# A graph network with LSTM windows and attention on eight cores: parts 1 and 3 of x and the second layer's constants loaded from ScalarE's queue

## The chip, the cores and the metric

The kernel runs on all eight cores of one Trainium2 chip, each on its own 16 of the 128 batches; the cores exchange nothing. The metric is the device time of the slowest core in microseconds, the median of several runs.

## The reference

The input x has 128 batches of 128 positions with 128 features, adj is a 128 x 128 matrix that all batches share. Two blocks follow one another, each with its input added and a layernorm behind it:

```
h = relu(adj @ (x  @ Wg0 + bg0))            # first graph layer
h = relu(adj @ (h  @ Wg1 + bg1))            # second graph layer
for p in 1..4:                               # windows of p positions
    h[:, last position of each window] = LSTM_p(window)   # p steps, gates i f g o
x = layernorm(x + h)
attn = softmax(mask(x Wq (x Wk)^T * scale + adj * alpha))
r = (attn @ (x Wv)) Wo + bo + x
r = r + gamma * (adj @ r - r) * is_parent
x = layernorm(x + r)
```

## The kernel before

Each core keeps x transposed (features on partitions), 16 batches side by side. The graph layers run in five groups of batches, GRAPH = [(0, 2), (2, 4), (4, 8), (8, 12), (12, 16)] (stages XW, z1, AGG1, g1 for the first layer, HW, z2, AGG2, h2, l2 for the second), the LSTMs in steps per window length and group (IH and HH products, gates G, cell C, output H), and the attention in eight groups of two batches. The LSTM products are made in parts: a weight is split into a rounded part (whi, ScalarE) and the rest (wlo, GpSimd or VectorE), and the products of the parts are added up.

The order of the work on TensorE, VectorE, ScalarE and GpSimd is written out in four lists, PE_ORDER, DVE_ORDER, ACT_ORDER and POOL_ORDER; an entry such as z1:2 is stage z1 of group 2. An engine takes its list strictly in that order, and each entry waits for semaphores. The beginnings of three lists, which the change concerns:

```
PE_ORDER:  XW:0 XW:1 AGG1:0 AGG1:1 XW:2 HW:0 HW:1 AGG1:2 AGG2:1 AGG2:0 XW:3 XW:4 HW:2 AGG1:3 IHo:0 IRo:0 ...
DVE_ORDER: z1:0 z1:1 gb:0 z1:2 z2:0 z2:1 l2:1 l2:0 z1:3 z1:4 z2:2 wlo:4 l2:2 ...
ACT_ORDER: g1:0 g1:1 g1:2 h2:1 h2:0 whi:0 whi:1 whi:2 whi:3 g1:3 Go:0 whi:4 ...
```

The loads are of these sizes on each core: five parts of the transposed x, one for each group of GRAPH (part 0 with the weight Wg0 192 KB, part 1 128 KB, parts 2 to 4 256 KB each); "first" (bg0 and the transposed adj, 128 KB); "second" (Wg1 and bg1, 128 KB); "columns" (the LSTM's gate biases and a few others, one column each, 18 KB); four LSTM input weights wih and three hidden weights whh, 256 KB each; "third" (constants of the attention, 576 KB); and x itself, 1024 KB. Two queues issue them, in program order: SP (SyncE) in the block from L409 on, and ScalarE's own queue at the head of its block (L499). On SP they are parts 0, 1, 2 (load_xT, L425), "second" (L429), parts 3, 4, wih 1, wih 2, whh 2, wih 3, whh 3, wih 4, whh 4 (load_weights, L419), "third" (L436) and x (L437); on ScalarE "first" (L502) and "columns" (L503). None of them waits for anything before it is issued.

Who waits for them: XW:n for part n; AGG1 and z1 (L626) once for "first"; HW and z2 (also L626) once for "second"; whi for its weight; and gb:0, the third entry of VectorE, for the columns. gb:0 adds the two biases and scales them (L579 bias_sum, L581, L583 gate_bias); the gates of the LSTM on ScalarE wait for it, Go:0 the first. VectorE's z1 adds bg0 to XW's product and writes projected, which AGG1 multiplies with adj; ScalarE's g1 is the relu of that, h1T. TensorE begins with eight matmuls on zeros. All matmuls but those of the few special stages are recorded at L728.

Of the kernel before, what the change touches and what calls it, by code (L numbers as in the profile page):

```python
# [14 lines left out]
NB_ALL, T, D = 128, 128, 128  # L15
# [28 lines left out]
X_PARTS = GRAPH  # L44
# [132 lines left out]
def graph_resnorm_kernel(nc, x, weight_x_t, first, second, third, columns, wih_t, whh_t, out):  # L177
    with ExitStack() as ctx:
        def sb(name, cols, dt=F32):
            return ctx.enter_context(nc.sbuf_tensor(name, [128, cols], dt))  # L180

        def sem(name):
            return ctx.enter_context(nc.semaphore(name))

        def bat(ap, b):
            return ap[:, b * 128:(b + 1) * 128]

        def cols(tile, group):

            return tile[:, group[0] * 128:group[1] * 128]  # L190
# [8 lines left out]
        def f32(ap):  # L199
# [7 lines left out]
        second_sb = sb("second_sb", len(SECOND) * 128)  # L207
# [24 lines left out]
        weight_xT_sb = sb("weight_xT_sb", D + GW)  # L232
# [35 lines left out]
        xT_loaded = [sem(f"xT_loaded{i}") for i in range(len(X_PARTS))]  # L268
        x_loaded = sem("x_loaded")
        first_loaded, second_loaded, third_loaded, columns_loaded = (  # L270
            sem(f"{n}_loaded") for n in ("first", "second", "third", "columns"))
# [4 lines left out]
        def nth(stage, *numbers):  # L276

            return max(TURNS[stage].index(n) for n in numbers) + 1

        def opens(stage, n):  # L280


            return TURNS[stage][0] == n
# [11 lines left out]
        def by(stage, n):  # L295

            return next(part for part in parts_of(stage) if n in TURNS.get(part, ()))

        def side(stage, n):

            if stage in ("FOLD", "MT"):
                return bank[bank_of[stage, n]]
            a, b = (GRAPH if stage in ("XW", "AGG1", "HW", "AGG2") else ATTEND)[n]
            if stage in ("VAL", "AV"):
                return bank[bank_of[stage, n]][:, 0:(b - a) * 129].rearrange("p (b c) -> p b c", c=129)
            return bank[bank_of[stage, n]][:, 0:(b - a) * 128]
# [4 lines left out]
        def by_value(group, first, last):  # L311

            return value[:, group[0] * VW:group[1] * VW].rearrange("p (b c) -> p b c", c=VW)[:, :, first:last]
# [13 lines left out]
        def by_position(tile, group):  # L327

            half = group[0] // HALF
            first = group[0] - half * HALF  # L330
            return tile[:, half * HALF * T:(half + 1) * HALF * T].rearrange("h (t b) -> h t b", b=HALF)[
                :, :, first:first + group[1] - group[0]]

        def graph_state(n):

            return side("AGG2", n).rearrange("h (t b) -> h t b", b=GRAPH[n][1] - GRAPH[n][0])
# [19 lines left out]
        def cell_tanh(k):  # L356

            return gate_tile(k, GG)

        def cell_of(k):  # L360
            return at_group(cell, k)
# [53 lines left out]
        @block.sync  # L415
        def _(sp):
            def load_weights(loaded, dst, src, p, first_p):
                part = slice((p - first_p) * 512, (p - first_p + 1) * 512)
                sp.dma_start(dst[:, part], src[:, part]).then_inc(loaded[p - first_p], 16)  # L419

            def load_xT(i):

                a, b = X_PARTS[i]
                part = slice(D + a * T if i else 0, D + b * T)
                sp.dma_start(weight_xT_sb[:, part], weight_x_t[:, part]).then_inc(xT_loaded[i], 16)  # L425

            for i in range(3):
                load_xT(i)
            sp.dma_start(second_sb[:], second).then_inc(second_loaded, 16)  # L429
            for i in range(3, len(X_PARTS)):  # L430
                load_xT(i)
            load_weights(ih_loaded, raw_ih, wih_t, 1, 1)
            for p in range(2, MAX_SKIP + 1):
                load_weights(ih_loaded, raw_ih, wih_t, p, 1)
                load_weights(hh_loaded, raw_hh, whh_t, p, 2)
            sp.dma_start(third_sb[:], third).then_inc(third_loaded, 16)  # L436
            sp.dma_start(x_sb[:], x).then_inc(x_loaded, 16)  # L437

            for g in TURNS["rs2"]:

                sp.wait_ge(done[by("nm2", g)], nth(by("nm2", g), g))
                sp.dma_start(cols(out, ATTEND[g]), cols(y2, ATTEND[g])).then_inc(out_stored[g], 16)
            for g in range(len(ATTEND)):
                sp.wait_ge(out_stored[g], 16)
# [54 lines left out]
        @block.scalar  # L499
        def _(act):  # L500

            act.dma_start(first_sb[:], first).then_inc(first_loaded, 16)  # L502
            act.dma_start(columns_sb[:], columns).then_inc(columns_loaded, 16)  # L503

            def copy(dst, src, **kw):
                return act.activation(dst, src, ACT.Copy, **kw)  # L506

            def run(stage, n):
                if stage == "whi":
                    loaded, raw, parts, a, b = WEIGHTS[n]  # L510
                    act.wait_ge(loaded, 16)
                    return copy(parts[0][:, a:b], raw[:, a:b])
                if stage == "va":
                    act.wait_ge(done["VAL"], nth("VAL", n))
                    return copy(by_value(ATTEND[n], 0, 129), side("VAL", n))
                if stage in ("xt", "at"):
                    product, dst = {"xt": ("XT", x1T), "at": ("AT", attnT)}[stage]
                    act.wait_ge(done[product], nth(product, n))
                    return copy(cols(dst, ATTEND[n]), side(product, n))
                if stage in ("g1", "h2"):  # L520
                    product, dst = {"g1": ("AGG1", h1T), "h2": ("AGG2", state[0])}[stage]
                    act.wait_ge(done[product], nth(product, n))
                    if stage == "h2":
                        return act.activation(by_position(dst, GRAPH[n]), graph_state(n), ACT.Relu)  # L524
                    return act.activation(cols(dst, GRAPH[n]), side(product, n), ACT.Relu)
                if stage == "kq":
                    act.wait_ge(done["KQ"], nth("KQ", n))
                    if opens("kq", n):
                        act.wait_ge(done["mt"], nth("mt", 0))
                    return act.activation(cols(query, ATTEND[n]), side("KQ", n), ACT.Identity, bias=key_bias)  # L530
                if stage in ("nm1", "nm2"):

                    which = int(stage[2]) - 1
                    tile = (x1, y2)[which]
                    act.wait_ge(done[f"rs{stage[2]}"], nth(f"rs{stage[2]}", n))
                    for b in range(*ATTEND[n]):
                        ins = act.activation(bat(tile, b), bat(tile, b), ACT.Identity, bias=shift[which][:, b:b + 1],
                                             scale=rstd[which][:, b:b + 1])
                    return ins
                if stage == "ex":  # L540
                    act.wait_ge(done["mx"], nth("mx", n))
                    for b in range(*ATTEND[n]):
                        ins = act.activation(bat(score, b), bat(score, b), ACT.Exp, bias=exp_bias[:, b:b + 1],
                                             scale=-1.0)
                    return ins

                act.wait_ge(done["C"], nth("C", n))
                return act.activation(cell_tanh(n), cell_of(n), ACT.Tanh, scale=0.5)  # L548

            first_gate = next(job for job in POSITION if job[0] in GATE_STAGES)  # L550
            for stage, n in jobs(ACT_ORDER):
                if stage not in GATE_STAGES:
                    run(stage, n).then_inc(done[f"{stage}_ACT" if stage in SHARED else stage], 1)
                    continue

                p, gate = LSTM[n][0], GATE_STAGES.index(stage)
                w = (p - 1) * 4 + gate
                if (stage, n) == first_gate:
                    act.wait_ge(done["gb"], nth("gb", 0))
                act.wait_ge(done[GATE_PRODUCTS[gate]], nth(GATE_PRODUCTS[gate], n))  # L560
                act.activation(gate_tile(n, gate), gate_psum(n, gate), ACT.Tanh,  # L561
                               bias=gate_bias[:, w:w + 1],
                               scale=(1.0 if gate == GG else 0.5) * (1.0 if p == 1 else 0.5)
                               ).then_inc(done[stage], 1)
# [410 lines left out]
```

## Time and profile before

| | us |
|---|---|
| median of 3 runs | 121.28 (121.21 to 121.87) |
| profiled execution | 121.85 |
| its span, slowest core (5) | 120.1 |
| spans of the cores | 119.0 to 120.1 |
| PE busy | 108.1 (90%) |
| DVE busy | 96.2 (80%) |
| ACT busy | 81.2 (68%) |
| POOL busy | 30.7 (26%) |

The span goes from the first to the last instruction of a core; what the time has beyond it lies around the instructions. PE is TensorE, DVE VectorE, ACT ScalarE, POOL GpSimd; SPq and ACTq are the queues from which loads are issued. The profile's DMA row is full from about 2 to 20 us, in which nearly all of the 4.87 MB that a core reads arrive; after that only results are written, at the end.

### The profile page before, as it was taken

The numbers are of one execution on the slowest core, as the hardware profiler recorded it, in microseconds if no ns is written. First come the engines' busy times: TensorE is split into PE (matmuls) and PEld (weight loads), VectorE is DVE, ScalarE is ACT, GpSimd is POOL, SyncE is SP. The second block draws the span as 40 slices with busy tenths as digits, with TensorE's granted clock in tenths as the row PEclk, the third lists the DMA queues.
The fourth block names the chain that finished last, engine by engine and source line by source line (L and its number), as shares of the span: only waits on it lengthen the run. The fifth ranks groups of instructions, "written<-read, shape, count | busy, mean of one in ns | idle before, by whom it ended". The sixth has DMA issues, their size and how long they took to land.

```text
span 120.1 us, 2275 instructions; the slowest of 8 cores (119.0 to 120.1 us)
## 1 busy us (share of the span) xinstructions
PE 108.1 (90%) x703; PEld 95.1 (79%) x703; DVE 96.2 (80%) x329; ACT 81.2 (68%) x184; POOL 30.7 (26%) x56
## 2 busy tenths in 40 slices
PE   6999996999999999999999999999689999997600
PEld 2689974988887888999999999998669989884300
DVE  0355409999899995998998987889979999999840
ACT  4025399679866748758767948656788999895050
POOL 0000497000000000000000000001689757385761
PEclk9999999999999999999999999999999999999855
DMA  3998996000000000000000000000000000103112
GB/s 88 214 230 179 352 342 215 8 0 0 0 3 8 0 0 0 0 0 0 5 0 0 0 0 5 0 0 0 0 5 3 0 0 3 50 2 134 44 44 87
DMA packets 3612, 6.07 MB, mean 51 GB/s; under 512 B 528, under 2 KB 2064, under 8 KB 3472
## 3 DMA queue, kind: packets, MB, share of 16 engines
q1 hardware_dynamic: 3312, 5.77, 17.2%
q10 hardware_dynamic: 288, 0.15, 0.4%
q8 instruction: 6, 0.10, 0.4%
q14 instruction: 6, 0.05, 0.2%
HBM read 4.87 MB, written 1.05 MB: 49 GB/s over the span
## 4 chain that ended last, share of the span: by engine, by line
PE 55%; DVE 21%; DMA 8%; SPq 4%; ACT 4%; issue 3%; POOL 2%; POOLq 0%; DVEq 0%
PE bank L728 54%; DMA x<-wih_t 8%; DVE stats L396 3%; DVE h1T L716 3%; DVE h1T L695 2%; DVE exp_bias L705 2%; SPq L419 2%; DVE x L683 2%; DVE y L720 2%; SPq L425 2%; ACT gate L561 2%; DVE moments L399 1%; DVE whh_lo L665 1%; POOL rstd L482 1%; DVE x_sb L671 1%
## 5 line engine op out<-in xcount | busy, mean ns | idle before, releaser
L561 ACT ACTIVATE gate<-bank,gate_bias 128x256 f32<-128x256 f32 (+2 forms) x78 | 39.7, 565 | 14.7 <-PE bank L728 14.3
L482 POOL TENSOR_TENSOR rstd<-rstd,neg_half 128x2 f32<-128x2 f32 x16 | 11.3, 710 | 70.9 <-DVE rstd L404 70.9
L728 PE MATMUL bank<-state_hi,wih_hi 128*128 128x256 f32 (+2 forms) x78 | 26.0, 336 | 0.8 <-ACT state_hi L524 0.8
L728 PE MATMUL bank<-state_hi,wih_lo 128*128 128x256 f32 (+2 forms) x78 | 25.5, 330 | 0.0
L728 PE MATMUL bank<-state_lo,wih_hi 128*128 128x256 f32 (+2 forms) x78 | 23.9, 335 | 0.3 <-DVE state_lo L631 0.3
L728 PEld LDWEIGHTS bank<-state_hi,wih_hi 128*128 128x128 f32 x78 | 14.7, 188 | 2.6 <-issue 1.4
L728 PE MATMUL bank<-hidden_hi,whh_hi 128*128 128x256 f32 (+2 forms) x48 | 15.1, 324 | 0.9 <-DVE hidden_hi L659 0.9
L728 PEld LDWEIGHTS bank<-state_lo,wih_hi 128*128 128x128 f32 x78 | 14.1, 189 | 1.9 <-DVE state_lo L631 0.8
L728 PEld LDWEIGHTS bank<-state_hi,wih_lo 128*128 128x128 f32 x78 | 14.7, 188 | 0.9
L728 PE MATMUL bank<-hidden_hi,whh_lo 128*128 128x256 f32 (+2 forms) x48 | 14.5, 312 | 0.0
L728 PE MATMUL bank<-hidden_lo,whh_hi 128*128 128x256 f32 (+2 forms) x48 | 12.8, 318 | 0.0
L548 ACT ACTIVATE gate<-cell 128x512 f32<-128x512 f32 (+2 forms) x22 | 11.1, 516 | 2.3 <-DVE cell L651 1.9
L728 PEld LDWEIGHTS bank<-hidden_hi,whh_hi 128*128 128x128 f32 x48 | 9.0, 188 | 1.7 <-issue 1.1
L728 PEld LDWEIGHTS bank<-hidden_hi,whh_lo 128*128 128x128 f32 x48 | 9.0, 188 | 0.2
L457 POOL TENSOR_TENSOR wih_lo<-x,wih_hi 128x512 fp32r<-128x512 f32 x4 | 5.5, 1391 | 12.8 <-ACT wih_hi L506 12.8
L728 PEld LDWEIGHTS bank<-hidden_lo,whh_hi 128*128 128x128 f32 x48 | 8.3, 188 | 0.6 <-DVE hidden_lo L376 0.2
L728 PE MATMUL bank<-first_sb,projected 128*128 128x128 f32 x64 | 8.2, 277 | 0.1
L728 PEld LDWEIGHTS bank<-first_sb,projected 128*128 128x128 f32 x64 | 7.9, 191 | 0.5 <-DVE projected L626 0.3
L626 DVE TENSOR_TENSOR projected<-bank,first_sb 128x512 f32<-128x512 f32 (+1 forms) x5 | 2.9, 585 | 5.2 <-PE bank L728 5.2
L646 DVE SCALAR_TENSOR_TENSOR cell<-gate 128x512 f32<-128x512 f32 (+2 forms) x10 | 5.9, 598 | 1.5 <-ACT gate L561 1.3
L637 DVE SCALAR_TENSOR_TENSOR gate<-gate 128x256 f32<-128x256 f32 (+2 forms) x12 | 6.0, 497 | 1.3 <-ACT gate L561 1.2
L659 DVE SCALAR_TENSOR_TENSOR hidden_hi<-gate 128x256 fp32r<-128x256 f32 (+2 forms) x12 | 5.9, 492 | 1.0 <-ACT gate L548 0.8
(92 smaller groups left out, 225.3 us busy)
## 6 DMA issues: line engine op xcount, KB each, us to landing
x<-wih_t SPq DMA_DIRECT2D x4, 256.0 KB, 8.9
x_sb<-x SPq DMA_DIRECT2D x1, 1024.0 KB, 10.6
out<-y SPq DMA_DIRECT2D x8, 128.0 KB, 1.8
weight_xT_sb<-weight_x_t SPq DMA_DIRECT2D x3, 256.0 KB, 6.8
attnT<-whh_t SPq DMA_DIRECT2D x3, 256.0 KB, 9.1
third_sb<-third SPq DMA_DIRECT2D x1, 576.0 KB, 8.2
weight_xT_sb<-weight_x_t SPq DMA_DIRECT2D x1, 192.0 KB, 3.2
first_sb<-first ACTq DMA_DIRECT2D x1, 128.0 KB, 3.5
```

Of the source, the lines that this page charges most:

```text
L396: ins = eng.bn_stats(stats[n][:, b * 6:b * 6 + 6], bat(tile, b))
L419: sp.dma_start(dst[:, part], src[:, part]).then_inc(loaded[p - first_p], 16)
L457: tt(parts[1][:, a:b], raw[:, a:b], f32(parts[0][:, a:b]), ALU.subtract).then_inc(done["wlo_POOL"], 1)
L482: ins = tt(columns_of, columns_of, neg_half[:, 0:b - a], ALU.pow)
L548: return act.activation(cell_tanh(n), cell_of(n), ACT.Tanh, scale=0.5)
L561: act.activation(gate_tile(n, gate), gate_psum(n, gate), ACT.Tanh, bias=gate_bias[:, w:w + 1], scale=(1.0 if gate == GG else 0.5) * (1.0 i ...
L626: return tt(by_batch(cols(dst, GRAPH[n])), by_batch(side(product, n)), spread(const[bias], GRAPH[n]), ALU.add)
L637: return stt(out=gate_tile(n, GI), in0=gate_tile(n, GI), scalar=1.0, in1=gate_tile(n, GG), op0=ALU.add, op1=ALU.mult)
L646: return stt(out=cell_of(n), in0=gate_tile(n, GI), scalar=1.0, in1=gate_tile(n, GG), op0=ALU.add, op1=ALU.mult)
L659: return stt(out=split_output(n)[0] if stage == "HI" else full_output(n), in0=gate_tile(n, GO), scalar=1.0, in1=cell_tanh(n), op0=ALU.add, ...
L716: ins = stt(out=bat(refined, b), in0=side("AV", n)[:, b - group[0], 0:128], scalar=exp_inv[:, b:b + 1], in1=bat(biased, b), op0=ALU.mult, ...
L728: return nc.tensor.matmul(dst, lhsT, rhs, start=start, stop=stop)
```

## The change

The parts of x with even numbers stay on SP, in their order, and the LSTM weights, "third" and x follow them as before. Parts 1 and 3 and "second" are issued by ScalarE, between "first" and "columns". ScalarE's queue then has "first", part 1, "second", part 3, "columns"; SP's has part 0, part 2, part 4, wih 1, wih 2, whh 2 and so on. Sizes, semaphores and waits stay as they are.

```diff
-            for i in range(3):
-                load_xT(i)
-            sp.dma_start(second_sb[:], second).then_inc(second_loaded, 16)
-            for i in range(3, len(X_PARTS)):
+
+            for i in range(0, len(X_PARTS), 2):
                 load_xT(i)
             load_weights(ih_loaded, raw_ih, wih_t, 1, 1)
...
             act.dma_start(first_sb[:], first).then_inc(first_loaded, 16)
+            for i in range(1, len(X_PARTS), 2):
+                a, b = X_PARTS[i]
+                part = slice(D + a * T, D + b * T)
+                act.dma_start(weight_xT_sb[:, part], weight_x_t[:, part]).then_inc(xT_loaded[i], 16)
+                if i == 1:
+                    act.dma_start(second_sb[:], second).then_inc(second_loaded, 16)
             act.dma_start(columns_sb[:], columns).then_inc(columns_loaded, 16)
```

## Rows read from the trace of the kernel before

**Rows 1.** Cores: span from first to last instruction, mean granted clock.

```profile
core 0: 119.2 us, clock 0.985
...
core 5: 120.1 us, clock 0.971
```

**Rows 2.** Stretches of core 5: length, busy time and count by engine, PEclk, DMA share, GB/s.

```profile
12.00:15.00 3.00, 3.00 (x26) 2.87 (x25) 1.48 (x3) 1.18 (x3) 1.42 (x2) 1.00 1.01 351
...
24.00:80.00 56.00, 56.00 (x351) 51.18 (x350) 50.23 (x111) 41.72 (x86) 0.00 (x0) 1.00 0.01 1
```

**Rows 3.** Waits of core 5, 0 to 21 us: total, times, longest.

```profile
ACT wih_hi L506 <- DMA x<-wih_t: 2.5, 2, 1.8
...
PE bank L728 <- ACT state_hi L524: 0.8, 1, 0.8
```

**Rows 4.** Chain of waits of core 5: start, length, what.

```profile
3.97 0.43 SPq L419
...
4.44 1.53 SPq L419
```

**Rows 5.** Timeline of core 5, ScalarE: start, length, engine, line, operation.

```profile
1.16 0.45 ACTq L503 DMA_DIRECT2D columns_sb<-columns  x1
1.65 1.28 ACT L525 ACT_TABLE_LOAD   x1 [1.65 <-PEq L966]
```

**Rows 6.** DMA issues, core 5, by issue (parts 1, columns, 3, 4, wih 2).

```profile
weight_xT_sb<-weight_x_t SPq DMA_DIRECT2D x1, 128.0 KB, 3.3
columns_sb<-columns ACTq DMA_DIRECT2D x1, 18.0 KB, 3.5
...
weight_xT_sb<-weight_x_t SPq DMA_DIRECT2D x1, 256.0 KB, 6.8
...
weight_xT_sb<-weight_x_t SPq DMA_DIRECT2D x1, 256.0 KB, 8.0
...
x<-wih_t SPq DMA_DIRECT2D x1, 256.0 KB, 10.1
```

**Rows 7.** The same of core 7, parts 1 and columns; last number: us to landing.

```profile
weight_xT_sb<-weight_x_t SPq DMA_DIRECT2D x1, 128.0 KB, 4.7
columns_sb<-columns ACTq DMA_DIRECT2D x1, 18.0 KB, 4.9
```

**Rows 8.** Timeline of core 0, ScalarE, whi:1; in brackets idle time before, releaser.

```profile
13.46 0.63 ACT L506 ACTIVATE wih_hi<-x 128x512 fp32r<-128x512 f32 x1 [1.12 <-DMA x<-wih_t]
```

**Rows 9.** Timeline of core 5, VectorE: first and last of gb:0, and z1:2.

```profile
5.66 0.16 DVE L579 TENSOR_TENSOR bias_sum<-columns_sb 128x16 f32<-128x16 f32 x1
...
6.06 0.17 DVE L583 COPY gate_bias<-bias_sum 128x4 f32<-128x4 f32 x1
...
7.43 0.69 DVE L626 TENSOR_TENSOR projected<-bank,first_sb 128x512 f32<-128x512 f32 x1 [1.20 <-PE bank L728]
```

**Rows 10.** Timeline of core 0: XW:0 and XW:1, XW:2, z1:2, AGG1:2 with AGG2.

```profile
4.56 1.88 PE L728 MATMUL bank<-weight_xT_sb 128*128 128x128 f32 x8
...
7.50 1.06 PE L728 MATMUL bank<-weight_xT_sb 128*128 128x128 f32 x8
...
8.60 0.69 DVE L626 TENSOR_TENSOR projected<-bank,first_sb 128x512 f32<-128x512 f32 x1 [1.20 <-PE bank L728]
...
9.34 2.05 PE L728 MATMUL bank<-first_sb,projected 128*128 128x128 f32 x16
```

**Rows 11.** Stretches of core 5 at its end (columns as in rows 2).

```profile
112.50:113.00 0.50, 0.00 (x0) 0.00 (x0) 0.50 (x5) 0.00 (x0) 0.09 (x1) 1.00 0.00 0
...
113.50:114.00 0.50, 0.50 (x2) 0.00 (x0) 0.22 (x2) 0.00 (x0) 0.42 (x2) 0.50 0.67 230
```

**Rows 12.** Timeline of core 5: TensorE's first matmuls, XW:0 and XW:1, g1:0.

```profile
1.17 3.21 PE L728 MATMUL bank<-zeros 128*128 128x512 bf16 x8 [1.17 <-DVE zeros L570]
...
4.22 1.05 PE L728 MATMUL bank<-weight_xT_sb 128*128 128x128 f32 x8
...
6.09 0.83 ACT L525 ACTIVATE h1T<-bank 128x256 f32<-128x256 f32 x2 [3.17 <-PE bank L728]
```

## The prediction, made before the changed kernel ran

> **What bounds the kernel now.** I read the cores first, then the stretches, then the start in order of time. The slowest core is 5 with a span of 120.1 us, and the median sort of core, 0, has 119.2 [rows 1]. From 24 to 80 us TensorE is busy for all 56 of 56 us [rows 2]: nothing in those stages absorbs a delay, so whatever the start loses is still lost at the end. Only before that does TensorE stand still, and there the loads set the time. On core 5 ScalarE, which converts the LSTM weights, waits 2.5 us for two weight loads, 1.8 us of it for one, and TensorE in turn 0.8 us for ScalarE's state_hi [rows 3]. So the start is a race between loads in order of need, and the question is what this change does to that order.
>
> **How two queues share.** Queue SP issues a load every 0.47 us (the eighth, wih 2, at 3.97), until the ninth, at 4.44, is held for 1.53 us [rows 4]; counted back, parts 3 and 4 of x go out at 2.56 and 3.03. ScalarE's queue issues at the same pace, the columns at 1.16 [rows 5], beside part 1 on SP. Of this second pair part 1, 128 KB, lands after 3.3 us and the bias columns, 18 KB, after 3.5 [rows 6]. On core 7 part 1 took 4.7 and the columns 4.9 [rows 7]; on each of the eight cores the columns landed 0.1 to 0.2 us after part 1, though they have a seventh of its bytes. So a load goes with the load of the same place in the other queue: the n-th of one lands with the n-th of the other, and small size buys nothing. This is the rule that I take for the changed order.
>
> By it the loads land in pairs: part 0 with "first"; part 2 with part 1; part 4 with "second"; wih 1 with part 3; wih 2 with the columns. Part 1 then has 704 KB ahead of or beside it where it had 466, "second" 1088 where it had 850, part 3 1600 where it had 1106; and the columns, which had 466, have 1874 KB. That is just the set which today is complete when wih 2 lands (five parts 1088, first and second 256, columns 18, two weights 512). So the columns should land when wih 2 lands now: on core 5 at 3.97 + 10.1 = 14.07 us [rows 4, 6], instead of 1.16 + 3.5 = 4.66 [rows 5, 6]. Core 0 began converting wih 2 at 13.46, out of a wait for its load [rows 8].
>
> **Who waits for the columns.** VectorE runs its list in order: z1:0, z1:1, gb:0, z1:2, z2:0. gb:0, three small operations, waits for columns_loaded; behind it stand z1:2, z2 and all else of VectorE. Now gb:0 runs from 5.66 to 6.23 on core 5 and VectorE then waits 1.20 us for TensorE until z1:2 begins at 7.43 [rows 9]. So the columns have cover until about 7.43 - 0.57 = 6.86; past this each microsecond delays z1:2, and with it AGG1:2, the matmul that reads it and behind which TensorE's list stands still (XW:3, XW:4 and HW:2 come after it). On core 0 z1:2 ends at 9.29 and AGG1:2 starts at 9.34 [rows 10].
>
> **The sum**, for core 5: columns 14.07; 0.05 to the start (the gap of [rows 10]); gb:0 0.57; z1:2 0.69 [rows 9]; 0.05; so AGG1:2 starts at 15.43. From there to the end core 0, which has no such wait on weights for its matmuls, needs 119.2 - 9.34 = 109.86 us [rows 1, 10]. Core 5's own remainder is longer by the weights that came late, and those will have landed by then, so I take core 0's: 15.43 + 109.86 = 125.3.
>
> **TensorE's pace after the hole.** "second" lands with part 4, at about what is now the 1088 KB place (part 3 has 1106: 2.56 + 6.8 = 9.4 [rows 6]); HW:0 and HW:1 are over about 1 us later, at some 10.5, and TensorE then has nothing for nearly 5 us. At the end of the kernel a pause does cost pace: the granted clock is 1.00 (2.4 GHz) between 112.5 and 113 us, where TensorE does nothing, and 0.50 (1.2 GHz) from 113.5 on [rows 11]. The start shows how long a slow pace lasts: on core 0 the eight matmuls of XW:0 and XW:1 take 1.88 us where eight of the same shape take 1.06 a little later [rows 10], so from the first matmul (1.17 here as on core 5 [rows 12]) to 6.44 it went slowly, 5.3 us; on core 5 the eight take 1.05 from 4.22 on [rows 12], so the slow stretch was at most 3.05 us from 1.17. At a loss of 1 - 1.06/1.88 = 0.44 that is 1.3 us (core 5) to 2.3 us (core 0), and 0 if the clock doesn't fall. I take 1.3, the row of the core that the sum is for. The span becomes 126.6.
>
> The profiled execution took 121.85 us, 1.75 above core 5's span, so 126.6 becomes 128.35. It lies 0.57 above the median of the runs (121.28), and I take that off as well: **127.8 us**.
>
> **What costs nothing.** ScalarE issues three loads more, 3 x 0.47 = 1.4 us; its table load moves from 1.65 to about 3.1 and is over by 4.4 [rows 5], and its first activation waits for TensorE until 6.09 on core 5 [rows 12]. If that cover were gone the cost would be 1.4 at most. Parts 1, 2 and 3 and "second" come later by up to some 2 us each, but all that they feed before AGG1:2 is done while VectorE waits for the columns; without that wait, a late part 1 (XW:1 reads it) or "second" would be next late, by about 1 us (850 KB to 1088). SP's queue is three loads shorter, so the weights are issued 1.4 us earlier, but they stand behind the same bytes; whatever comes early is covered, for ScalarE reaches the first weight only after g1:2, which needs AGG1:2. The third constants and x_sb keep their place by bytes.
>
> The Trainium skill ("DMA: Bandwidth & Descriptors", section "Issuing engines are not separate DMA queues") says that loads from several engines run on the same 16 DMA engines, and that only the sequencer's issue time is saved. By that alone the change saves three issues of SP, for which nothing waits, and the time stays at 121.3, as in the second rival. That loads of both queues run interleaved agrees with rows 6 and 7; the sentence leaves open that the order of landing changes with the queue, on which the sum rests.
>
> **The rivals.**
> 1. *Shares by bytes.* If the two queues get equal bytes rather than equal places, the 658 KB of ScalarE's queue are through when SP has moved its three parts (704 KB): the columns land with part 4, now 3.03 + 8.0 = 11.0 [rows 6]. AGG1:2 at 12.4, span 122.3, time 122.3 + 1.75 - 0.57 = **123.4**, 124.7 with the slow pace. If the loads also ran at 351 GB/s from 3 us on, as between 12 and 15 [rows 2], 1874 KB would have moved by some 7.7 and landed by 9.5: 122.0. For it: nothing in the pairs; against it: 18 KB that landed behind 128 KB. It bounds the wait from below.
> 2. *The columns come in time.* If ScalarE's queue is served ahead of SP's, its 658 KB land at about 5.9 us (part 1 has 466 KB and lands at 1.15 + 3.3 = 4.45, part 3 has 1106 and lands at 9.4; the place between by bytes), inside the cover: no step changes, **121.3**. Against it again [rows 7]: the columns were not served ahead of part 1.
> 3. *Faster.* SP's queue is the one that is held [rows 4]; with three loads off it and a second queue in flight the weights arrive sooner, the 2.5 us of waiting on ScalarE go [rows 3], and core 5 gains the 0.9 us that part it from core 0 [rows 1]: 121.28 - 0.9 = **120.4**. It decides only if the columns land before 6.9; later than that the gain is used up by the hole within a microsecond.
>
> **Chances.** Columns with wih 2: 0.64 (own range 125.5 to 129.6: the upper end has the slow pace at 2.3 instead of 1.3 and the profiled rather than the median execution). Shares by bytes, or faster loads under the first rule: 0.23, 122 to 125.5. In time: 0.07. Faster: 0.06. A measurement here tells 0.5%, 0.6 us, from no change. So slower by more than that 0.87, within 0.07, faster 0.06; the range 122.6 to 129.6 leaves out the two last cases and the rim of the others.
>
> **What would show it.** In the profile after: the columns' time to landing from 3.5 to about 11 us (issue at some 2.6); bias_sum starting near 12 to 14 us instead of 5.66 and as much as 9 us of VectorE idle ahead of it; TensorE's hole between HW:1 and AGG1:2; the next matmuls at the slow pace; ScalarE without a wait for wih. The rule of pairs is wrong if the columns land before wih 2 by more than a microsecond, and the whole prediction if bias_sum starts before 7 us.

## The result, and the profile after

The changed kernel takes 128.12 us (median of 6 runs, 127.31 to 128.91) against 121.29 for the kernel before in the same series: a ratio of 1.0543 [1.0509 to 1.0576], slower. (The ratios, here and below, leave out executions in which one die was disturbed or which took over 1.5% longer than the kernel's shortest, so a median and its ratio need not agree.) The profiled execution took 127.93 us, its slowest core 126.1, so 1.83 lies around the span.

The cores of the changed kernel, as [rows 1] of before:

```profile
core 0: 124.0 us, clock 0.977
core 1: 120.9 us, clock 0.991
...
core 3: 123.1 us, clock 0.984
...
core 7: 126.1 us, clock 0.955
```

Before, all eight lay within 1.1 us of one another. Now they lie 5.2 apart, and the slowest has the lowest clock. The pages show where (the granted clock in 40 slices, before and after, then the chain that ended last after the change, by line):

```profile
PEclk9999999999999999999999999999999999999855
...
PEclk9999559999999999999999999999999999999975
...
PE bank L732 60%; DMA columns_sb<-columns 8%; DVE stats L396 3%; DVE h1T L720 3%; DVE h1T L699 2%; DVE exp_bias L709 2%; DVE x L687 2%; DVE y L724 2%; DVE moments L399 1%; POOL rstd L480 1%; ACT gate L565 1%; DVE x_sb L675 1%; ACTq L504 1%; PE bank L741 1%; DVE rstd L404 1%
```

The clock is at 5 in slices five and six (12.6 to 18.9 us), and an 18-KB load now holds 8% of the chain, the share that the loads of wih held on the page before. The loads of core 7 that were issued in the first 3 us (KB each, median us from issue to landing; by start, part 1 goes out at 1.15, "second" at 1.63, part 3 at 2.11, the columns at 2.59):

```profile
weight_xT_sb<-weight_x_t ACTq DMA_DIRECT2D x1, 256.0 KB, 9.0
...
weight_xT_sb<-weight_x_t ACTq DMA_DIRECT2D x1, 128.0 KB, 4.2
second_sb<-second ACTq DMA_DIRECT2D x1, 128.0 KB, 6.9
columns_sb<-columns ACTq DMA_DIRECT2D x1, 18.0 KB, 10.7
```

And the load that SP issued beside the columns, wih 2 (the same view, 2.55 to 2.65 us):

```profile
x<-wih_t SPq DMA_DIRECT2D x1, 256.0 KB, 10.5
```

The columns need 10.7 us where they needed 3.5 and 4.9 [rows 6, 7], 0.2 more than the load of the same place in the other queue. What follows from it, in the timeline of core 7 (start, length, engine, line, operation, idle time before and its releaser):

```profile
3.07 1.28 ACT L529 ACT_TABLE_LOAD   x1 [3.07 <-issue]
...
8.68 1.13 PE L732 MATMUL bank<-second_sb,h1T 128*128 128x128 f32 x8 [0.34 <-DMA second_sb<-second]
...
13.29 0.18 DVE L583 TENSOR_TENSOR bias_sum<-columns_sb 128x16 f32<-128x16 f32 x1 [6.60 <-DMA columns_sb<-columns]
...
13.79 0.68 DVE L630 TENSOR_TENSOR projected<-bank,first_sb 128x512 f32<-128x512 f32 x1
...
14.52 3.78 PE L732 MATMUL bank<-first_sb,projected 128*128 128x128 f32 x16 [4.71 <-DVE projected L630]
```

bias_sum, the first operation of gb:0, began at 5.66 before [rows 9]; now it begins at 13.29 out of a wait of 6.60 us. z1:2 stands behind it, and AGG1:2 behind z1:2: it starts at 14.52 where core 0 had 9.34, and its sixteen matmuls take 3.78 us instead of 2.05 [rows 10]. The stretches of this core (busy time and count on PE, PEld, DVE, ACT, POOL, then the granted clock, the DMA share and GB/s):

```profile
12.00:12.50 0.50, 0.00 (x0) 0.00 (x0) 0.00 (x0) 0.00 (x0) 0.00 (x0) 0.97 1.06 370
14.50:15.00 0.50, 0.48 (x2) 0.48 (x3) 0.50 (x2) 0.00 (x0) 0.00 (x0) 0.50 1.13 382
19.00:19.50 0.50, 0.50 (x5) 0.50 (x5) 0.21 (x1) 0.50 (x2) 0.10 (x1) 0.71 0.12 49
19.50:20.00 0.50, 0.50 (x7) 0.50 (x6) 0.24 (x1) 0.50 (x2) 0.50 (x1) 1.00 0.04 16
```

TensorE has nothing to do around 12 us, and the clock goes to 0.50 (1.2 GHz); it is back at 1.00 (2.4 GHz) from 19.5. From 24 to 80 us TensorE of this core is busy for all of the 56 us, so nothing absorbs what was lost, as before [rows 2].

There is a second late load, on other cores. Core 3 got its columns at 11.0, yet AGG1:2 starts at 13.53 there (timeline of core 3, the same kernel):

```profile
7.57 1.22 PE L732 MATMUL bank<-weight_xT_sb 128*128 128x128 f32 x4 [1.94 <-DMA weight_xT_sb<-weight_x_t]
...
8.58 1.95 PE L732 MATMUL bank<-first_sb,projected 128*128 128x128 f32 x8
...
10.32 1.91 PE L732 MATMUL bank<-weight_xT_sb 128*128 128x128 f32 x8
...
11.02 0.18 DVE L583 TENSOR_TENSOR bias_sum<-columns_sb 128x16 f32<-128x16 f32 x1 [1.77 <-DMA columns_sb<-columns]
...
13.53 1.95 PE L732 MATMUL bank<-first_sb,projected 128*128 128x128 f32 x16
```

XW:1 waits 1.94 us for part 1, which landed 0.2 us behind part 2, and then everything goes at half pace until about 13.5. Cores 0 and 4 wait 2.02 and 2.66 us for it. So there are two candidates for the loss, the columns and part 1, both late by their place, and the question for the experiments is what each is worth.

### The profile page after: what moved, and what is told of

It reads as the page before. It is cut to its first block, busy times and chain, and to the rows that moved or that the text cites. A ratio compares the mean times of both kernels' runs of the same rounds, so it can differ in the third digit from the quotient of the medians.

```text
span 126.1 us, 2275 instructions; the slowest of 8 cores (120.9 to 126.1 us)
## 1 busy us (share of the span) xinstructions
PE 110.6 (88%) x703; PEld 98.2 (78%) x703; DVE 95.3 (76%) x329; ACT 81.0 (64%) x184; POOL 30.2 (24%) x56
## 3 DMA queue, kind: packets, MB, share of 16 engines
q1 hardware_dynamic: 2880, 5.24, 13.8%
## 4 chain that ended last, share of the span: by engine, by line
PE 61%; DVE 20%; DMA 8%; ACT 2%; issue 2%; POOL 2%; ACTq 1%; POOLq 0%
PE bank L732 60%; DMA columns_sb<-columns 8%; DVE stats L396 3%; DVE h1T L720 3%; DVE h1T L699 2%; DVE exp_bias L709 2%; DVE x L687 2%; DVE y L724 2%; DVE moments L399 1%; POOL rstd L480 1%; ACT gate L565 1%; DVE x_sb L675 1%; ACTq L504 1%; PE bank L741 1%; DVE rstd L404 1%
## 5 line engine op out<-in xcount | busy, mean ns | idle before, releaser
L565 ACT ACTIVATE gate<-bank,gate_bias 128x256 f32<-128x256 f32 (+2 forms) x78 | 39.7, 566 | 14.8 <-PE bank L732 14.5
L732 PE MATMUL bank<-hidden_hi,whh_lo 128*128 128x256 f32 (+2 forms) x48 | 14.5, 312 | 0.0
L732 PE MATMUL bank<-first_sb,projected 128*128 128x128 f32 x64 | 10.2, 317 | 4.7 <-DVE projected L630 4.7
L732 PEld LDWEIGHTS bank<-first_sb,projected 128*128 128x128 f32 x64 | 9.5, 226 | 5.4 <-DVE projected L630 4.9
L529 ACT ACTIVATE h1T<-bank 128x512 f32<-128x512 f32 (+1 forms) x5 | 2.6, 511 | 13.1 <-PE bank L732 13.1
```

What stands on the lines that cost most here:

```text
L732: return nc.tensor.matmul(dst, lhsT, rhs, start=start, stop=stop)
```

## The experiments

The theory: a load lands with its partner of the same place in the other queue, whatever its size; the columns in fifth place hold VectorE's list, that makes the hole and the hole takes the clock. The rivals: bytes decide and not places; two queues cost by themselves; part 1 is what costs. One more rival, that the queues take turns by packets (the pieces into which the profile divides a load), is taken up with the second experiment.

**The columns alone late.** The kernel before, with nothing but the columns moved, to SP behind wih 2:

```diff
+                if p == 2:
+                    sp.dma_start(columns_sb[:], columns).then_inc(columns_loaded, 16)
...
-            act.dma_start(columns_sb[:], columns).then_inc(columns_loaded, 16)
```

> The kernel before, its order of loads on SP untouched, but the columns issued on SP behind wih 2. Nothing but the columns comes late. Theory (the wait of gb:0 for the columns): they land 0.1 to 0.2 us behind wih 2, at 11.5 to 14.2 us by core, AGG1:2 starts 1.36 us later, the slowest core at about 15.6, TensorE's clock falls in the hole, and the time is 127 to 129, as after the change. Rival (the loss comes from two queues at once, or from part 1 and second): 121.3 to 122.

Measured: 129.03 us, ratio 1.0619 [1.0584 to 1.0653]. The timeline of its slowest core, 1:

```profile
14.27 0.18 DVE L580 TENSOR_TENSOR bias_sum<-columns_sb 128x16 f32<-128x16 f32 x1 [8.39 <-DMA columns_sb<-columns]
...
15.51 3.78 PE L729 MATMUL bank<-first_sb,projected 128*128 128x128 f32 x16 [6.16 <-DVE projected L627]
```

Late columns suffice for the whole loss, slow matmuls included, with only "first" left on ScalarE's queue. On this core they came 1 us later than on core 7 of the change (14.27 against 13.29), so that the ratio is above the change's proves nothing; nor does the run show that nothing else was lost in the change.

**Places or bytes.** The kernel before, with three more loads of the same 18 KB (into tiles that nothing reads) ahead of the columns on ScalarE's queue, which puts the columns fifth behind few bytes:

```diff
+            for i in range(3):
+                act.dma_start(scratch[i][:], columns).then_inc(scratch_loaded[i], 16)
             act.dma_start(columns_sb[:], columns).then_inc(columns_loaded, 16)
```

> The kernel before, with three extra loads of the columns' 18 KB into tiles that nothing reads, on ScalarE's queue between first and columns: 54 KB more, but the columns in fifth place of their queue. Rule of places: they land 0.1 to 0.2 us after SP's fifth load, part 3 of x, at 8.7 to 9.8 us by core, AGG1:2 starts at 10.1 to 11.2 instead of 8.4 to 9.9, and the time is 122 to 123.2. Rule of bytes: the columns land after 146 + 54 KB on their queue, with part 1, at 4.5 to 6.0, inside their cover, and the time stays at 121.3.

Measured: 126.34 us, ratio 1.0291 [1.0217 to 1.0365], profiled 124.52. By places the direction was right and the expected size too small. The loads issued between 1.1 and 3.6 us, core 4:

```profile
weight_xT_sb<-weight_x_t SPq DMA_DIRECT2D x1, 128.0 KB, 3.6
second_sb<-second SPq DMA_DIRECT2D x1, 128.0 KB, 6.7
scratch<-columns ACTq DMA_DIRECT2D x3, 18.0 KB, 5.6
columns_sb<-columns ACTq DMA_DIRECT2D x1, 18.0 KB, 8.8
```

Issue by issue the scratch loads land 3.8, 5.6 and 6.8 us after theirs, 0.1 to 0.2 behind part 1, part 2 and "second"; the columns, fifth, 8.8 after theirs, 0.7 behind part 3. By equal bytes these 72 KB would have been in soon after part 1. So bytes do not decide. Whether places do, or packets, no run here can tell, since the loads have equally many. The row of ScalarE's queue on the pages of this run and of the changed kernel (packets, MB, share of 16 engines), five loads in each:

```profile
q10 hardware_dynamic: 720, 0.21, 1.1%
...
q10 hardware_dynamic: 720, 0.67, 1.9%
```

That is 144 packets a load, whether the five hold 0.21 MB or 0.67, and SP's row went from 3312 to 2880, three times 144, when the change took three loads from it. Turns by packets would give the same pairs as turns by places; a load that makes fewer or more packets was not run.

bias_sum starts between 9.6 and 11.5 us by core (10.3 to 13.3 in the change), later than I had expected, and on cores 6 and 7 AGG1:2 then takes 3.10 us instead of 2.05.

**The rule undone.** The changed kernel, still with 530 KB on ScalarE's queue, but part 1 back in second place on SP and the columns second on ScalarE's:

```diff
-            for i in range(0, len(X_PARTS), 2):
+            for i in (0, 1, 2, 4):
...
             act.dma_start(columns_sb[:], columns).then_inc(columns_loaded, 16)
+            act.dma_start(second_sb[:], second).then_inc(second_loaded, 16)
+            a, b = X_PARTS[3]
+            part = slice(D + a * T, D + b * T)
+            act.dma_start(weight_xT_sb[:, part], weight_x_t[:, part]).then_inc(xT_loaded[3], 16)
```

> Two of the three loads stay on ScalarE's queue, in the order first, columns, second, part 3; SP has parts 0, 1, 2, 4 and then the weights. By places: part 1 and the columns at 466 KB as before, second with part 2 at 850, part 3 with part 4 at 1362. Theory (the places of the columns and of part 1 are all of the loss): columns 0.1 to 0.2 us after part 1 at 4.5 to 6.0, no wait at gb:0, part 2 up to 0.7 us and part 3 up to 1.6 us later than before and just in time for XW:2 and XW:3: 121.3 to 122.3. Rival (two busy queues cost by themselves): 123 or more.

Measured: 122.19 us, ratio 1.0056 [1.0025 to 1.0088]. What is left of the change costs some 0.7 us (0.3 to 1.1 by the interval; on core 0 XW:2 waits 1.09 us for part 2), and two busy queues by themselves cost no more than that; the rest of the 5.4% is the places of the columns and of part 1.

**Taking the wait off VectorE's list.** Twice gb:0 was moved back in VectorE's list of the changed kernel, so that z1:2 no longer stands behind the columns.

```diff
-z1:0 z1:1 gb:0 z1:2 z2:0 z2:1 l2:1 l2:0 z1:3 z1:4 z2:2 ...
+z1:0 z1:1 z1:2 z2:0 z2:1 l2:1 l2:0 z1:3 z1:4 gb:0 z2:2 ...
```

> The changed kernel with gb:0 moved in VectorE's list from ahead of z1:2 to behind z1:4; loads as changed. If the wait for the columns were all of the loss, the time would come back to 121.3 to 121.9. My theory says that two losses lie over one another: on cores 3 and 4 after the change TensorE idles 1.9 and 2.7 us for part 1, which now lands near 7.6, and AGG1:2 at 13.53 and 12.79 there follows on that and not on the columns. With the columns' wait gone these cores stay as they are, 123.1 at the most, and cores 5 and 7 fall back to them: 124 to 125. If neither counted (only a general slowing of the loads by two queues), it would stay at 127 to 128.

Measured: 129.7 us, ratio 1.0655 [1.0625 to 1.0685], a clear miss. The wait was gone, but the three small operations now fell beside GpSimd's subtractions (timeline, core 1):

```profile
18.41 1.22 DVE L583 TENSOR_TENSOR bias_sum<-columns_sb 128x16 f32<-128x16 f32 x1
...
19.56 1.26 POOL L455 TENSOR_TENSOR whh_lo<-attnT,whh_hi 128x512 fp32r<-128x512 f32 x1
...
19.66 1.19 DVE L585 TENSOR_SCALAR gate_bias<-bias_sum 128x16 f32<-128x16 f32 x1
...
20.89 1.18 DVE L587 COPY gate_bias<-bias_sum 128x4 f32<-128x4 f32 x1
...
22.80 1.13 PE L732 MATMUL bank<-first_sb,projected 128*128 128x128 f32 x8 [2.56 <-DVE projected L630]
```

They take 1.2 us each where they took 0.17 in [rows 9], and z2:2 behind them makes TensorE wait 2.56 us. So the run says nothing on the columns. The second time gb:0 went in front of l2:1, ahead of GpSimd's work:

```diff
-z1:0 z1:1 gb:0 z1:2 z2:0 z2:1 l2:1 l2:0 ...
+z1:0 z1:1 z1:2 z2:0 z2:1 gb:0 l2:1 l2:0 ...
```

> The changed kernel with gb:0 between z2:1 and l2:1, where VectorE stood idle for 1.4 us in the run with gb:0 behind z1:4. That run gave 129.7 and no verdict on the columns: its gb:0 took 3.6 us instead of 0.57 beside GpSimd's weight subtractions (each of its last two operations as long as one of those, 1.2 us), and z2:2 behind it kept TensorE waiting for 2.56 us. Here gb:0 ends before GpSimd begins. Theory of two losses: the columns' wait is gone from AGG1:2, but part 1 still lands near 8 us on half of the cores, AGG1:2 starts there at 12.9 to 14.0 as in that run, and the time is 125.5 to 127. Rival (the columns are all of the loss): 121.3 to 122.5.

Measured: 127.8 us (126.09 at best), ratio 1.0428 [1.0346 to 1.0509]. The number is near what two losses would give, but not for that reason. Its slowest core, 3 (126.0 us), had its part 1 in time and its columns at 13.8:

```profile
13.79 0.38 DVE L583 TENSOR_TENSOR bias_sum<-columns_sb 128x16 f32<-128x16 f32 x1 [3.47 <-DMA columns_sb<-columns]
...
14.20 1.19 DVE L585 TENSOR_SCALAR gate_bias<-bias_sum 128x16 f32<-128x16 f32 x1
...
15.42 1.18 DVE L587 COPY gate_bias<-bias_sum 128x4 f32<-128x4 f32 x1
...
17.19 1.27 DVE L630 TENSOR_TENSOR projected<-bank,first_sb 128x512 f32<-128x512 f32 x2
...
18.01 2.04 PE L732 MATMUL bank<-first_sb,projected 128*128 128x128 f32 x8 [3.57 <-DVE projected L630]
```

The new cover did not reach so far: the columns now held z1:3, and the small operations met GpSimd again. Elsewhere the profile is cleaner. Core 4, with part 1 in time and a wait of 0.46 us for the columns, starts AGG1:2 at 9.10 and ends at 118.6; core 5 waits 2.38 us for part 1, starts it at 13.15 and ends at 122.4. The kernel before with the same list is the control:

> The kernel before with gb:0 between z2:1 and l2:1 in VectorE's list, as in the earlier experiment with that list, and the queues as they were: it prices that list by itself. If the list costs nothing where the columns are early: 121.2 to 121.9 us, bias_sum in 0.17 us. If the three small operations are slow at that place whatever the queues: 122.5 or more.

Measured: 121.71 us, ratio 1.0009 [0.9979 to 1.0039], bias_sum in 0.17 us: that list costs nothing where the columns are early.

**Part 1 alone late.** The changed kernel with the columns second on ScalarE's queue, which pushes part 1 to the third place:

```diff
             act.dma_start(first_sb[:], first).then_inc(first_loaded, 16)
+            act.dma_start(columns_sb[:], columns).then_inc(columns_loaded, 16)
             for i in range(1, len(X_PARTS), 2):
```

> The changed kernel with the columns moved ahead of part 1 on ScalarE's queue: first, columns, part 1, second, part 3. If the columns' place were all that matters: 121.3 to 122. By places part 1 becomes third and pairs with part 4 (978 KB), second pairs with wih 1 (1362), part 3 with wih 2 (1874): the columns land with part 2, at 5 to 8 us, part 1 at 8 to 9, XW:1 waits 2.5 to 4 us for it, second lands at 10 to 11, AGG1:2 starts at 12.5 to 14, and part 3 lands at 11.5 to 14, just ahead of XW:3: 125 to 128, no better than the change.

Measured: 125.38 us, ratio 1.0341 [1.0268 to 1.0414]. No core waits for the columns; XW:1 waits on all eight, the longest on core 6:

```profile
8.49 1.22 PE L732 MATMUL bank<-weight_xT_sb 128*128 128x128 f32 x4 [3.32 <-DMA weight_xT_sb<-weight_x_t]
```

Since part 1 is a place later here than in the change, one more run put the columns third, behind part 1:

```diff
                 if i == 1:
+                    act.dma_start(columns_sb[:], columns).then_inc(columns_loaded, 16)
                     act.dma_start(second_sb[:], second).then_inc(second_loaded, 16)
-            act.dma_start(columns_sb[:], columns).then_inc(columns_loaded, 16)
```

> The changed kernel with the columns third on ScalarE's queue (first, part 1, columns, second, part 3), so that they pair with part 4 and part 1 stays where the change put it. Places: columns land with part 4, 6.7 to 9 us, so gb:0 is held for less than a microsecond on any core, and on a core where part 1 is late not at all. Theory that a late part 1 is a loss of its own (XW:1 waits 1.5 to 3 us for it on some cores, AGG1:2 at 12.5 to 13.5 there): 123.5 to 125.5 us, with no wait of bias_sum over 1 us. Rival, that the columns were all of the loss: 121.3 to 122.3, with AGG1:2 before 10.5 us on every core.

Measured: 125.44 us (124.43 to 128.96), ratio 1.0224 [1.0184 to 1.0264]. It is slower than the kernel before, but by how much is not well known: the two medians would give 1.030. The timeline of core 0, with core 7 the slowest at 122.6:

```profile
8.26 0.71 PE L732 MATMUL bank<-weight_xT_sb 128*128 128x128 f32 x4 [2.66 <-DMA weight_xT_sb<-weight_x_t]
...
8.80 1.90 PE L732 MATMUL bank<-first_sb,projected 128*128 128x128 f32 x8
...
9.35 0.16 DVE L583 TENSOR_TENSOR bias_sum<-columns_sb 128x16 f32<-128x16 f32 x1
...
13.19 2.05 PE L732 MATMUL bank<-first_sb,projected 128*128 128x128 f32 x16
```

bias_sum starts straight behind z1:1, out of no wait, and still AGG1:2 comes at 13.19. Against the expectation bias_sum waits more than a microsecond on cores 2 and 4 (1.31 and 1.11), but these two start AGG1:2 at 11.81 and 10.37, where the two cores that end last have 13.19 and 13.37. "Second" and part 3 are a place later than in the change; part 3 makes cores 4 and 6 wait 1.4 us, and those end at 121.5 and 121.8. The four runs together: neither load late 1.0056, part 1 late and the columns not 1.02 to 1.03, the columns alone 1.0619, both (the change) 1.0543. The two losses do not add up. AGG1:2 waits for whichever is later, on core 7 the columns at 14.5, on core 3 part 1 at 13.5, and the slowest core sets the time.

**The pace.** Two runs add matmuls on the zeros (nothing reads their result), 18 and then 26, to the kernel with the columns alone late, ahead of AGG1:2, so that TensorE is busy while it waits:

```diff
+                if (stage, n) == ("AGG1", 2):
+                    for i in range(18):
+                        mm(bank[N_BANKS - 1][:], zeros[:, 0:128], zeros[:], True, True)
```

> As the kernel with the late columns on SP, and 18 matmuls on zeros (128x512, bf16, into the bank that AGG1:2 is about to use) between HW:1 and AGG1:2, 18 x 0.22 = 3.9 us of work in the hole. Theory (about 2 us of the loss is pace, the clock at 0.50 after the hole): AGG1:2 starts when it did, the granted clock stays 1.00, its sixteen matmuls with AGG2 take 2.0 us instead of 3.4 to 3.8, and the time is 1.5 to 2.4 us below the kernel with the late columns alone. Rival (the slow pace has another cause, such as the loads): no gain, or a loss where the filling runs past the columns.

Measured with 18: 128.37 us, ratio 1.0568 [1.0522 to 1.0615], 0.66 less than without them, not the 1.5 to 2.4 expected, and too little for the two intervals to part. Seven cores kept their clock, and core 2 did AGG1:2 in 2.05 us; core 6 took 2.85 for it and sets the time, and one core is enough. TensorE had stood still for 1.94 us there and for 2.46 on core 2, so the length of the pause alone doesn't tell which core falls.

> The late columns on SP with 26 instead of 18 matmuls on zeros in the hole: 26 x 0.22 = 5.6 us, from about 9.3 to 14.9 us. With 18 the clock held on seven cores of the profiled execution but fell on core 6, where 1.94 us of hole were left, and that core was the slowest. Theory (pace is about 2.5 us of the loss): no core falls to 0.50, AGG1:2 starts at 15 to 15.6 on all cores, the remainder is 109.5 to 110, and the time is 126.3 to 127.2, 2 to 2.7 us below the late columns without filling. Rival (pace matters less, and the 0.7 us gained with 18 were all of it): 128.3 or, by the filling, more.

Measured with 26: 126.42 us, ratio 1.0423 [1.0363 to 1.0484], 2.6 less than without (2.4 by the ratios, since the two were run in different series). Core 1, which had 3.78 us and 127.7 above, now shows:

```profile
9.03 5.78 PE L729 MATMUL bank<-zeros 128*128 128x512 bf16 x26
...
13.48 0.17 DVE L580 TENSOR_TENSOR bias_sum<-columns_sb 128x16 f32<-128x16 f32 x1 [6.93 <-DMA columns_sb<-columns]
...
14.72 2.05 PE L729 MATMUL bank<-first_sb,projected 128*128 128x128 f32 x16
```

This core ends at 124.2, 109.5 after AGG1:2 began, where without the fill it needed 127.7 - 15.51 = 112.2. The pace after the hole is worth some 2.7 us on that core, and 2.4 to 2.6 in the time of the kernel. The fill only buys back part of a loss that the order of loads makes; no kernel here beats the one before.

## Why the prediction was right

It said 127.8 us and 128.12 was measured. The path was the predicted one, late columns through gb:0 and z1:2 to AGG1:2 and the slow matmuls behind it; that the number came so close is in part luck, as the points on the sum show. Point by point:

- **The rule of places** held, in the change and in the runs made for it: 0.1 to 0.3 us between the columns and wih 2 on all eight cores, 0.2 between part 2 and part 1 on six of them, and small loads that gained nothing by their size. It is looser elsewhere: part 1 landed 0.6 us after part 2 on core 7 and 1.0 on core 2, and part 3 came 1.4 us after wih 1, its partner, on core 7 and 1.7 on core 0. The pair is the rule, not the exact time. That places make the pairs, and not the equal packets, was not shown.
- **The columns with wih 2**, 14.07 predicted, 13.29 on core 7: 0.8 early (12.90 on core 5, for which the sum was made). By core bias_sum starts between 10.3 and 13.3. SP issued wih 2 at 2.56 instead of 3.97, and its time to landing grew only from 10.1 to 10.5.
- **VectorE's list as the transmitter**: bias_sum to AGG1:2 was put at 1.31 us and took 1.23.
- **The remainder** of 109.86 from core 0: cores 0 and 1 of the changed kernel, whose AGG1:2 kept its pace, need 109.6 and 109.4 (124.0 - 14.42 and 120.9 - 11.52). The term was right.
- **TensorE's pace** is the mis-sized term. I took 1.3 us from the bounds 0 to 2.3, by the row of core 5. On core 7 AGG1:2 costs 1.73 more (3.78 against 2.05) and XW:3 and XW:4 0.57 more (2.52 for the sixteen against 1.95 before): 2.3, the other end, and 2.4 to 2.7 with the fill as the measure. From AGG1:2 to its end core 7 needs 126.1 - 14.52 = 111.6 us, some 2.1 more than cores 0 and 1. On core 5 the 1.3 was near: its AGG1:2 takes 3.38. The slow stretch lasted from 14.5 to about 19.2, nearly as long as the one that core 0 had at its start [rows 10], and not as core 5's [rows 12]. It stayed hidden in the total, since the columns were 0.8 early.
- **The total** came right by errors that cancel. On core 7 AGG1:2 started 0.9 us before the 15.43 of the sum, and from there to the end it took 0.4 more than the sum had (111.6 against 111.2), so the span was 126.1 instead of 126.6. The step from span to median was put at 1.75 - 0.57 = 1.18 and came out at 128.12 - 126.1 = 2.02, 0.8 more: the 0.57 had no reason beyond one execution of the kernel before. And the sum was for core 5, which ended at 124.8; that core 7 ended 1.3 later was not foreseen.
- **"What costs nothing"** held for ScalarE: its table load runs from 3.07 to 4.35 and the first activation waits for TensorE until 6.89. It did not hold for part 1. I wrote that without the columns' wait it would be late by about 1 us; it is 2 to 3 us on some cores, and with the half pace behind it AGG1:2 comes late by 4.6 us on core 3 and 3.3 on core 4 against the same cores before, worth 2 to 3% in the run with the columns third. On cores 3 and 4 it, and not the columns, sets AGG1:2. The total survived because the columns were later on the core that ends last.
- **The rivals**: shares by bytes, and columns in time, fall with the landings; the faster one too: ScalarE no longer waits for wih, the gain it named, and it buys nothing behind the hole.
- The sentence of the Trainium skill ("DMA: Bandwidth & Descriptors", "Issuing engines are not separate DMA queues") would have given 121.3. That the loads of both queues interleave, as it says, agrees with the landings in pairs (0.1 to 0.3 us between the columns and wih 2); but moving loads changed the order of landing too, and with it the time, by 5.4%.

## What to carry to other kernels

Count places, not bytes: with two queues in flight, and loads of equally many packets as here, expect the n-th load of one to land near the n-th of the other. Issue loads in the order in which they are needed, whatever their size: a small load takes a whole place too, and pushes back what stands behind it (with the columns ahead of part 1, XW:1 waited for it up to 3.32 us, and in the change up to 2.66). Look for the first entry of an in-order list that waits for a load, because everything behind it inherits the delay, and price a hole in TensorE's work with the slow matmuls after it (here 2.1 to 2.7 us on top of it, on the cores that end last). When a wait is taken out, look at each core for the next one before calling its cause the whole: here the second late load did not show on the slowest core, and decided when other cores ended.

## What the runs showed of the hardware

- Operations of VectorE on 128x16 elements take 0.17 us alone and about 1.2 us beside GpSimd's subtraction of 1.26 us, so a list may not be re-ordered by the lengths that its entries had elsewhere. In the run with gb:0 behind z1:4, core 7 has both: bias_sum took 0.17 us just ahead of a subtraction that began at 14.72, and the next of the three, from 14.79, took 1.24. Not every operation is hit: on core 1 of that run z1's operation of 128x512 at 17.80, one of whose inputs is a bank, kept its 0.69 us beside the subtractions (17.09 to 19.59).
- TensorE ran at half pace without a recorded fall. In the run with the columns third, core 7 stood still for 1.62 us, and then eight matmuls took 1.95 us (timeline, then a stretch):

```profile
7.24 1.23 PE L732 MATMUL bank<-weight_xT_sb 128*128 128x128 f32 x4 [1.62 <-DMA weight_xT_sb<-weight_x_t]
...
8.26 1.95 PE L732 MATMUL bank<-first_sb,projected 128*128 128x128 f32 x8
...
8.00:11.00 3.00, 3.00 (x16) 3.00 (x15) 0.85 (x4) 0.77 (x2) 0.00 (x0) 1.00 1.04 316
```

  Sixteen matmuls in 3 us at a granted clock of 1.00; in the changed kernel core 4, after a wait of 2.66 us for part 1, did 1.95 for eight at 0.50. The length of a matmul showed the pace in both, the clock's column only in one. Whether a record is missing or another limit is at work stays open.
- Which core gets its loads late changes from run to run (columns on core 3 at 11.0 in the change, at 13.8 with gb:0 moved; in the six executions of the change core 1 ended between 120.9 and 126.3 us), so a core's own history before is a poor guide to it.
